# Gated cross-attention block on eight cores: another order of loads and products in the opening, and GpSimd normalising x

**Profiler page.** The page is one execution under the profiler, slowest core; times in us unless marked ns, Lnnn a source line. Parts: engine busy times, 40 slices in busy tenths (PEclk is TensorE's granted clock), DMA queues, the critical chain, the costliest instruction groups (busy, mean ns, idle before and its releaser), DMA issues.

```text
span 382.7 us, 6233 instructions; the slowest of 8 cores (380.4 to 382.7 us)
## 1 busy us (share of the span) xinstructions
PE 370.3 (97%) x1974; PEld 315.3 (82%) x1974; DVE 277.8 (73%) x685; ACT 235.6 (62%) x563; POOL 157.5 (41%) x220
## 2 busy tenths in 40 slices
PE   6799999999999999999999999999999999999996
PEld 4577887999889898888889988877887888888885
DVE  5587867877987788547387779766879987589514
ACT  4444457888798876655478887986656443733410
POOL 1341324364446543423206653775555456160000
PEclk9899999999999999999999999999999999999999
DMA  7954544547545665243323556385168011002002
GB/s 174 320 149 117 126 94 95 104 102 175 154 99 161 175 165 134 67 104 84 83 61 100 143 153 176 78 243 152 27 174 242 26 29 27 2 0 82 29 0 110
DMA packets 29423, 43.40 MB, mean 113 GB/s; under 512 B 4176, under 2 KB 10576, under 8 KB 29392
## 3 DMA queue, kind: packets, MB, share of 16 engines
q1 hardware_dynamic: 29392, 43.01, 43.0%
HBM read 20.98 MB, written 5.24 MB: 69 GB/s over the span
## 4 chain that ended last, share of the span: by engine, by line
PE 78%; DVE 10%; ACT 4%; POOL 3%; DMA 2%; issue 2%; SPq 1%; DVEq 0%; POOLq 0%
PE job L577 17%; PE job L664 9%; PE score L672 9%; PE out L672 8%; PE job L591 8%; PE out L646 8%; PE tr L623 7%; PE score L609 4%; PE score L612 4%; PE out L591 2%; DMA first_stage<-wv 2%; DVE pT L973 2%; DVE probs L960 2%; ACT probs L805 1%; POOL wo_second_parts L1139 1%
## 5 line engine op out<-in xcount | busy, mean ns | idle before, releaser
L1158 POOL TENSOR_SCALAR probs<-probs,inv_sums 128x256 f32<-128x256 f32 (+1 forms) x128 | 67.4, 539 | 121.7 <-DVE inv_sums L967 121.7
L805 ACT ACTIVATE probs<-probs,neg_max 128x256 f32<-128x256 f32 (+1 forms) x128 | 70.8, 558 | 15.2 <-DVE neg_max L960 14.8
L973 DVE TENSOR_TENSOR pT<-tr,pT 128x512 fp32r<-128x512 f32 (+1 forms) x96 | 53.0, 593 | 9.7 <-ACT pT L817 8.5
L960 DVE CUSTOM_DVE_ANT_0 probs<-score,band 128x256 f32<-128x256 f32 (+1 forms) x128 | 57.1, 482 | 2.7 <-PE score L612 1.8
L577 PE MATMUL job<-ctxT,wqk 128*128 128x512 f32 x192 | 53.3, 412 | 1.5 <-DVE xT L935 0.5
L817 ACT ACTIVATE pT<-tr 128x512 fp32r<-128x512 f32 (+1 forms) x96 | 45.4, 520 | 14.9 <-PE tr L623 14.5
L577 PE MATMUL job<-xT,wqk 128*128 128x512 f32 x180 | 47.2, 399 | 0.0
L623 PE MATMUL tr<-ident,probs 128*128 128x128 f32 x320 | 44.0, 274 | 0.3 <-DVE pT L973 0.2
L646 PE MATMUL out<-pT,v 128*128 128x256 f32 (+3 forms) x256 | 42.4, 308 | 0.0
L577 PEld LDWEIGHTS job<-ctxT,wqk 128*128 128x128 f32 x192 | 33.9, 190 | 9.5 <-DVE ctxT L924 1.6
L623 PEld LDWEIGHTS tr<-ident,probs 128*128 128x128 f32 x320 | 36.6, 140 | 4.2 <-DVE pT L973 1.1
(11 more groups left out here) (134 smaller groups left out, 626.0 us busy)
## 6 DMA issues: line engine op xcount, KB each, us to landing
k_twice<-k_hi SPq DMA_DIRECT2D x64, 128.0 KB, 3.5
q_stack<-q_parts SPq DMA_DIRECT2D x64, 128.0 KB, 2.3
heads<-out_sb SPq DMA_DIRECT2D x12, 256.0 KB, 4.5
heads_raw<-heads SPq DMA_DIRECT2D x8, 384.0 KB, 5.1
ring<-wk SPq DMA_DIRECT2D x9, 256.0 KB, 4.7
ring<-wq SPq DMA_DIRECT2D x9, 256.0 KB, 3.7
x<-x SPq DMA_DIRECT2D x8, 256.0 KB, 8.0
ring<-wo SPq DMA_DIRECT2D x8, 256.0 KB, 3.9
```

Source lines behind the costliest of these rows:

```text
L805: act.activation(probs[:, h, score_span(i)], probs[:, h, score_span(i)], ACT.Exp, bias=neg_max[:, c:c + 1], scale=-1.0, accum_out=sums[:, ...
L960: nc.vector.tensor_tensor_reduce(out=probs[:, h, score_span(i)], in0=score_ps[h][:, 0:n], in1=band[:, at_key:at_key + n], scale=-(HEAD ** ...
L973: dve.tensor_tensor(pT[:, h, LO, first:first + n, :], tr_ps[h][:, 0:n * P].rearrange("p (n m) -> p n m", m=P), pT[:, h, HI, first:first + ...
L1158: pool.tensor_scalar(probs[:, h, score_span(i)], probs[:, h, score_span(i)], inv_sums[:, c:c + 1], 1.0, ALU.mult, ALU.mult).then_inc(norme ...
```

**Timings so far.**

- time, median of 3 runs: 384.91 us (384.44 to 385.6)
- the profiled execution's own time: 385.16 us
- its span (slowest core): 382.7 us
- TensorE (PE) busy: 370.3 us, 97% of the span
- VectorE (DVE) busy: 277.8 us, 73%
- ScalarE (ACT) busy: 235.6 us, 62%
- GpSimd (POOL) busy: 157.5 us, 41%
- TensorE in the chain that ended last: 78% of the span

**Computes.**

```python
x = x + tanh(g_xattn[0]) * xattn(layernorm(x), ctx, ctx, Wq, Wk, Wv, Wo)   # x, ctx: (16, 512, 512)
x = x + tanh(g_ffn[0]) * ffn(layernorm(x), W_r, W_k, W_v, mu_r, mu_k)

# xattn: 16 heads of 64; keys and values from ctx; only |i - j| <= 128 is seen
q, k, v = query @ Wq, key @ Wk, value @ Wv                     # Wq, Wk, Wv: (512, 1024)
scores = where(|i - j| > 128, -inf, q @ k.T / sqrt(64))
out = (softmax(scores) @ v) @ Wo
# ffn: token shift
x_prev = x moved by one token, zero first
r = sigmoid((mu_r * x + (1 - mu_r) * x_prev) @ W_r.T)
k = (mu_k * x + (1 - mu_k) * x_prev) @ W_k.T
out = r * (square(relu(k)) @ W_v.T)
```

**Patch.** The context's chunks and v's weights are loaded in pairs ahead of everything else. v of all four tiles is accumulated in four banks at once, pair by pair; for the last pair each tile is finished in turn. x is loaded behind the four pairs, ahead of k's first weights and the rest. k of the first step follows v. The first eight jobs get a bank each, out of all eight banks. The low part of v's third chunk of weights, among others, is computed by GpSimd. The normalisation of x moves from VectorE to GpSimd, for both batches. k of the second step has a buffer of its own for its high part, and its doubling is issued ahead of the first stacking of q.

```diff
 def startup():
-    out = [split("ctx", 0, 0), split("k", 0)] + [split("ctx", 0, d) for d in range(1, DT)]
-    out += [split("v", 0, d) for d in range(DT)]
-    out += [job("k", 0), ("stats", 0, 0), job("v", 0, 0, 0), ("stats", 0, 1), ("apply", 0, 0), split("q", 0),
-            job("v", 0, 0, 1), ("apply", 0, 1), ("stats", 0, 2), ("stats", 0, 3), split("k", 1),
-            job("x", 0, 0), job("v", 0, 0, 2), ("apply", 0, 2), ("apply", 0, 3), split("ctx", 1, 0), job("x", 0, 1),
-            job("v", 0, 0, 3), job("x", 0, 2), job("x", 0, 3), split("ctx", 1, 1), job("k", 1),
+    out = [split(name, 0, d) for d in range(DT) for name in ("ctx", "v")]
+    out += [("stats", 0, 0), ("apply", 0, 0), ("stats", 0, 1), ("apply", 0, 1), split("k", 0), ("stats", 0, 2),
+            job("v", 0, 0, 0), job("v", 0, 0, 1), ("apply", 0, 2), ("stats", 0, 3), ("apply", 0, 3),
+            job("v", 0, 0, 2), job("v", 0, 0, 3), split("k", 1), job("k", 0), split("q", 0), job("x", 0, 0), job("x", 0, 1),
+            split("ctx", 1, 0), job("x", 0, 2), job("x", 0, 3), split("ctx", 1, 1), job("k", 1),
             split("ctx", 1, 2), job("q", 0), split("ctx", 1, 3), ("stats", 1, 0), split("q", 1), ("stats", 1, 1),
...
-BY_VECTOR = [c for n, c in enumerate(CHUNKS[:15]) if n not in (6, 8, 9, 10, 12)]
+BY_VECTOR = [c for n, c in enumerate(CHUNKS[:15]) if n not in (5, 7, 8, 9, 10, 12)]
...
-BANK_OF = [n % 4 if n < START_JOBS else n % 2 for n in range(len(JOBS))]
+JOB0, JOB1, OUT0, OUT1, SCORE0, SCORE1, TR0, TR1 = range(8)
+START_BANKS = [JOB0, JOB1, OUT0, OUT1, SCORE0, TR0, TR1, SCORE1] + [n % 4 for n in range(START_JOBS - 8)]
+BANK_OF = [START_BANKS[n] if n < START_JOBS else n % 2 for n in range(len(JOBS))]
...
+        second_k_hi = at("second_k_hi", X1 + 8 * KB, [P, N], F32R)
...
-            for c in range(9):
+            for c in range(2 * DT):
                 load_chunk(c)
             load_x(0)
-            for c in range(9, FIRST_STAGE + RING):
+            for c in range(2 * DT, FIRST_STAGE + RING):
                 load_chunk(c)
             load_x(1)
             double_k(0)
...
+            double_k(1)
             stack_q(0)
-            double_k(1)
             stack_q(1)
...
+            def project_v_first():
+
+                tiles = range(TILES)
+                for d in range(DT):
+                    for at_once in ([tiles] if d < DT - 1 else [[t] for t in tiles]):
+                        for a, c in ((HI, HI), (LO, HI), (HI, LO)):
+                            if (a, c) == (HI, HI):
+                                pe.wait_ge(split_hi, CHUNKS.index(("v", 0, d)) + 1)
+                            else:
+                                pe.wait_ge(*split_done(("ctx", 0, d) if a == LO else ("v", 0, d)))
+                            for t in at_once:
+                                last = pe.matmul(job_bank(("v", 0, 0, t))[:, :], ctxT[0][:, a, d, t * P:(t + 1) * P],
+                                                 wv_p[:, c, d, :], start=d == 0 and (a, c) == (HI, HI),
+                                                 stop=d == DT - 1 and (a, c) == (HI, LO))
+                        if d == DT - 1:
+                            last.then_inc(job_full, 1)
...
             def scores(s, i):
                 if (s, i) == (0, 0):
                     pe.wait_ge(other_rows_zero, 2)
+                    pe.wait_ge(job_done, job_value(("k", 1)))
...
-            def ln_apply(b, t):
-                if (b, t) == (1, 3):
-                    dve.wait_ge(job_full, job_value(("x", 1, 0)))
-                dve.wait_ge(rstd_ready, TILES * b + t + 1)
-                dve.tensor_scalar(xn_tile(b, t), x_tile(b, t), mean_var[:, t, 0:1], rstd[:, t:t + 1],
-                                  ALU.subtract, ALU.mult).then_inc(x_normed, 1)
...
+            def ln_apply(b, t):
+                if (b, t) == (1, 3):
+                    pool.wait_ge(job_full, job_value(("x", 1, 0)))
+                wait_alone(pool, rstd_ready, TILES * b + t + 1, pool_passed)
+                pool.tensor_scalar(xn_tile(b, t), x_tile(b, t), mean_var[:, t, 0:1], rstd[:, t:t + 1],
+                                   ALU.subtract, ALU.mult).then_inc(x_normed, 1)
```

More of the change, by code:

```diff
@@ L381, in job_bank @@
         def job_bank(what):
-            return (job_ps + out_ps)[BANK_OF[JOBS.index(what)]]
+            return (job_ps + out_ps + score_ps + tr_ps)[BANK_OF[JOBS.index(what)]]
         def job_parts(what):
@@ L392, in job_parts, with k_hi_of @@
                 return [v[b][:, t, :, a, :] for a in (HI, LO)], job_bank(what)[:, :].rearrange("p (h d) -> p h d", h=VH)
-            dst = [q_parts[:, a, :] for a in (HI, LO)] if what[0] == "q" else [k_hi[:, :], None]
+            dst = [q_parts[:, a, :] for a in (HI, LO)] if what[0] == "q" else [k_hi_of(what[1])[:, :], None]
             return dst, job_bank(what)[:, :]
+        def k_hi_of(s):
+            return second_k_hi if s == 1 else k_hi
         def of_head(h):
@@ L455, in double_k @@
                         sp.dma_start(k_twice[to * HEAD:(to + 1) * HEAD, s % 2, h, :].bitcast(F32),
-                                     k_hi[h * HEAD:(h + 1) * HEAD, :].bitcast(F32)).then_inc(k_doubled, 16)
+                                     k_hi_of(s)[h * HEAD:(h + 1) * HEAD, :].bitcast(F32)).then_inc(k_doubled, 16)
             def load_heads(b, t):
@@ L561, in project_qk @@
                 src = xT[b] if name == "q" else ctxT[b]
-                first = name == "k" and s == 0
                 if half != 1:
                     bank_free(what)
-                    if not first:
-                        pe.wait_ge(*split_done(weights_for(name, s)))
+                    pe.wait_ge(*split_done(weights_for(name, s)))
                     if name == "q":
@@ L572, in project_qk @@
                     d, a, c = order[n]
[L573 to L576, removed]
                     last = pe.matmul(bank[:, :], wqk[:, pair % 2, "qk".index(name), a, d, :], src[:, c, d, :],
@@ L620, in turn_probs @@
                         pe.wait_ge(tr_done, m - 1)
+                    else:
+                        pe.wait_ge(job_done, START_JOBS)
                     pe.wait_ge(normed, 8 * s + 2 * q + h + 1)
@@ L725, in _ @@
                         turn_x(which)
+                    elif which == ("v", 0, 0, 0):
+                        project_v_first()
+                    elif which[:3] == ("v", 0, 0):
+                        pass
                     elif which[0] == "v":
@@ L795, in job_hi_part @@
                 act.wait_ge(job_full, job_value(what))
-                if what[0] in "qk" and what[1] > 0:
+                if what[0] in "qk" and what[1] > 0 and what != ("k", 1):
                     act.wait_ge(q_stacked if what[0] == "q" else k_doubled, 64 * what[1])
@@ L931, in job_lo_part @@
                         rows = of_head(h)
-                        last = dve.tensor_tensor(k_lo[rows, what[1] % 2, h, :], bank[rows, :], k_hi[rows, :].bitcast(F32), ALU.subtract)
+                        last = dve.tensor_tensor(k_lo[rows, what[1] % 2, h, :], bank[rows, :], k_hi_of(what[1])[rows, :].bitcast(F32),
+                                                 ALU.subtract)
                     last.then_inc(job_done, 1)
@@ L1060, in _ @@
                     ln_stats(*what)
-                elif kind == "apply":
-                    ln_apply(*what)
                 elif kind == "scores":
@@ L1191, in _ @@
                     ln_rstd(*what, ln_step, rstd_ready)
+                elif kind == "apply":
+                    ln_apply(*what)
                 elif kind == "proj" and what[2] in (1, 3) and what[1] > 0:
```

**After the run.** Change in run time: +1.3%.

The changed kernel takes 390.15 us (median of 6 runs, 387.6 to 390.77) against 384.68 us (6 runs of the kernel before beside it, 384.1 to 385.6): ratio of the runs 1.0127, 95% interval 1.0105 to 1.0148. It is slower by 1.3% by this ratio; the medians lie 5.5 us apart. The spans of the eight cores, 380.4 to 382.7 us before, are now 383.7 to 389.0 us.

A forecast was written before the change was run, and what follows sets the result against it. The prediction took TensorE as the bound from about 18 us: a 5.3 us lead, less 2.3 us idle ahead of k, brings q 3.0 us earlier; less 0.4 us for the clock, 382.3 us, range 380.4 to 384.6.

The forecast's parts named there:

- lead of 5.3 us: Opening, v's products: 48 products done by 18.0 us where before it was 26, a lead of 22 products.
- 2.7 us given back: Ahead of k and behind: TensorE idles 2.3 us for k's low half at 20.3 us; 0.4 us for a lower clock.
- two normalisations, each about 1.0 us: GpSimd's queue ahead of k's low half: each normalisation of x twice a 256-wide one's 539 ns, plus 0.55 us root.
- from about 18 us on TensorE is the bound: After the opening: TensorE 97% busy over the span, so time won earlier should arrive at the end almost whole.
- Then k, four turns of x, k of the second step and q follow without holes: Behind the wait for k: no further holes, first q near 28.6 instead of 31.60 us, 3.0 us earlier.
- The way to the other side that the prediction named: GpSimd's single queue delivers k's low half and the last x some 5 us late, clock falls: 387 us; slower 0.08.
- the hole that was to be removed: Opening: TensorE waits for data, busy 0.97 us between 11 and 14 us, then mean granted clock 0.56 until 17.4.

**Why the prediction was wrong.**

The prediction said 382.3 us, 0.7% faster, from a lead of 5.3 us for v's products in the opening less 2.7 us given back. The measured time is 390.15 us against 384.68. Two steps failed. The normalisation on GpSimd took twice the time that the prediction gave it, and this made the kernel slower. And time won in the opening did not reach the end: with the normalisation left on VectorE, too, the kernel was not faster.

- **The main cause is the normalisation of x on GpSimd.** A tile of 128x512 takes 2.07 us there and takes VectorE 0.54 to 0.76 us. With the normalisation put back on VectorE and all the rest of the change kept, the kernel took 385.8 us; with the normalisation moved to GpSimd and nothing else changed, the old kernel took 391.0 us, 5.8 us more than it took without the move. The change without the move is neutral to slightly slower (ratio 1.003, interval 1.001 to 1.005).
- **The lead of v came on some cores only.** The prediction had the 48 products of v done at 18.0 us. On the slowest core they ended at 17.75 us, and the stretch of half clock from 14 to 17.4 us was gone; over the cores they ended at 17.4 to 21.1 us. That stretch, from which the lead was reckoned, was there on four cores of the old kernel; the other four held the full clock from 14 to 18 us and started the first q at 30.0 to 30.7 us, where the slowest started it at 31.6.
- **The step that failed first is a size:** "two normalisations, each about 1.0 us", taken as twice GpSimd's 0.54 us for softmax's 256-wide scaling. That figure is a mean over 256- and 384-wide tiles (256-wide alone 0.48 us), so the row was read a little wrong, which matters less. The scaling takes one per-partition operand and a constant. The normalisation takes two per-partition operands, subtract and multiply, and measured 2.07 us. Which of these differences makes it slow no run here separates.
- Nor did the forecast add up GpSimd's whole queue. Four tiles of 2.07 + 0.56 us and three low halves of 1.3 us fill GpSimd from 14.9 to 30.0 us almost without a pause. On the slowest core k's low half came at 21.87 us where 20.3 was forecast, the hole ahead of k was 4.2 us instead of 2.3, and the clock behind it cost 1.6 us (12 products in 4.48 us instead of 2.88) where 0.4 was allowed.
- **The second step that failed is "from about 18 us on TensorE is the bound".** Between 21.1 and 28.7 us the chain that ended last ran over VectorE alone in the old kernel (start us, us, engine, tile, line; the last row is k of the second step):

```profile
21.13 0.69 DVE v L935
21.82 0.81 DVE first_xn L950
22.63 0.61 DVE stats L940
...
26.06 1.44 DVE first_xn L950 x2
27.50 0.60 DVE ctxT L924
28.10 0.61 DVE xT L935
...
28.75 3.01 PE job L577 x12
```

  TensorE was busy nearly all the while, with v's later tiles. Making v earlier by itself therefore doesn't make q earlier. With VectorE normalising again TensorE waited 1.9 to 2.1 us for a normalised tile on six cores and 2.2 to 2.9 us for x's low halves on seven; the first q started at 30.0 to 32.8 us, no earlier than in the old kernel (30.0 to 31.8), and not at the 28.6 us of the forecast. With x's work put first on VectorE it started at 28.7 to 30.7 us, but then TensorE waited for the fourth turn of x and for the context's third chunk, and the time was still 386.3 us.
- **"Then k, four turns of x, k of the second step and q follow without holes" stopped too early.** Behind q stood a hole that the prediction never looked at. On the slowest core the third chunk of the second batch's context was issued at 31.6 us instead of 26.8 and converted 6.8 us later, and TensorE waited 3.7 us, at a lower clock afterwards. The loads are issued in the order of the program. Two things held this one back: its buffer, which GpSimd freed only at 29.99 us by the low half of q's weights, and k's doubling with the small loads, which stand ahead of it and ended 1.6 us later still. Both come from GpSimd's queue: with VectorE normalising the hole closed by itself, and changing the order of the loads then added nothing (386.3 against 385.8 us). With GpSimd still normalising, putting the context's loads ahead of the doubling took the time to 387.7 us, 2.4 us less than the changed kernel's. Moving k's second doubling back behind the stacking of q gave 388.4 us, which is not clear of the noise.
- The way to the other side that the prediction named is in kind what happened: GpSimd late and the clock falling in the hole. It gave 387 us for k's low half some 5 us late; here 1.6 us late was enough, with the second hole, for 390. Only 0.08 was given to being slower. The old trace's GpSimd was busy for 6.8 of the 16 us from 14 to 30 us and looked free; in the changed kernel it was busy for 14.2 of them.
- The Trainium skill, GPSIMD Engine Reference, section "4.1 Engine selection", puts elementwise work on VectorE and calls GpSimd about half as fast for two-input operations and roughly at line rate for one-input ones. The trace agrees with the choice and not with the size: this operation has one tensor input and at 2.07 us takes 3.8 times VectorE's undisturbed 0.54 us.

What stays open is whether the pairing of v's loads can pay at all. With the normalisation on VectorE, the first product's wait for v's first weights (0.4 to 3.7 us, different on every core) and VectorE's queue stood against its lead; no run took away both. Nor do the runs show what delays a chunk of the context that is issued late.

**What to carry to other kernels.**

Before an operation moves to another engine, take its time there from a row with the same kinds of operands, and add up that engine's queue over the stretch where its results are awaited; a low busy share over the whole span says nothing about those 16 us. A lead on one product is worth only what the chain to the next product leaves: follow the chain of waits past the point of the gain, over every engine, up to where the old kernel's order is met again. Where one engine issues the loads in the order of the program, whatever waits for a result (here k's doubling) holds up every load behind it, and a load also waits for whoever frees its buffer, so a late result comes back as a second hole elsewhere. And where the time is the slowest core's, look at all cores: here both the hole that was to be removed and the lead were there on some of them only.

**What the runs showed of the hardware.**

GpSimd's subtract-and-multiply with two per-partition operands took 2.07 to 2.09 us for 128x512 on every core of the changed kernel, 4.3 times its 0.48 us for scaling half as many elements by one operand and a constant. VectorE's same operation took 0.55 us alone and 1.50 us when a split on GpSimd ran beside it, as in the kernel with the normalisation put back:

```profile
15.05 0.55 DVE L974 TENSOR_SCALAR first_xn<-x,mean_var,rstd 128x512 f32<-128x512 f32 x1 [0.68 <-POOL rstd L1175]
...
17.32 1.29 POOL L1163 TENSOR_TENSOR wqk<-first_stage,wqk 128x512 fp32r<-128x512 f32 x1
17.39 1.50 DVE L974 TENSOR_SCALAR first_xn<-x,mean_var,rstd 128x512 f32<-128x512 f32 x1 [0.67 <-POOL rstd L1175]
```

The Trainium skill, SBUF — State Buffer, section "SBUF: two separate sides", says of the pair of ports that VectorE and GpSimd share that a GpSimd instruction and a VectorE instruction in a two-port mode, or with two SBUF inputs, hold it one at a time, each for the whole instruction, while the other waits. The trace agrees with a wait: the VectorE instruction that took 1.50 us began 0.07 us after GpSimd's of 1.29 us and ended 0.28 us behind it. That this is less than the 0.55 us it takes alone, no run explains.

TensorE's clock made some holes cost more than their wait: behind 4.17 us without products the granted clock was 0.62 in the next 4 us, and 12 products took 4.48 us where 2.88 us is usual. It did not fall behind every hole: on another core of the same execution 2.68 us without products were followed by 12 products in 3.04 us at a granted clock of 1.00.
